# A two-layer relational graph convolution: eight loop products of layer 1 moved behind its last basis products

### What is the reference?

```python
def _rgcn_layer(h, basis, comp, loop_w, bias, src, dst, etypes, enorm):
    hsrc = h[src]
    coef = comp[etypes]
    msg = jnp.zeros_like(hsrc)
    for b in range(basis.shape[0]):
        msg = msg + coef[:, b:b + 1] * (hsrc @ basis[b])
    msg = msg * enorm
    agg = jax.ops.segment_sum(msg, dst, num_segments=h.shape[0])
    return agg + bias + h @ loop_w
...
h0 = jnp.maximum(_layernorm(x, axis=-1), 0.0)
h = jax.nn.relu(_rgcn_layer(h0, basis1, comp1, loop_w1, bias1, ...))
h = jax.nn.relu(_rgcn_layer(h, basis2, comp2, loop_w2, bias2, ...))
h = h + h0
return x + layernorm(h) * ln_g + ln_b
```

### Which lines change?

For the last eight tiles of layer 1 (ET - 8 to ET - 1) the loop product is no longer made inside the tile. Three of them are made behind the last tile's last basis product and ahead of the sum of its equal rows, the other five behind that sum; they alternate between the banks psT[1] and psM[1]. The split rows of the first six of these tiles stay until then in free halves of hiA, loA, hiB and loB and in the place of the second loop weight in loop_hi and loop_lo; the split of that weight moves from tile 4 of layer 1 (ScalarE) and the end of layer 1 (VectorE) to tiles 1 and 3 of layer 2. ScalarE copies the eight products to free slots of xg, five of the copies between the splits of the second layer's basis matrices. One more trip of layer 1's loop on TensorE and VectorE is unrolled.

```diff
+    ND = 8
+    LATE_HEAD = 3
+        def rows_hi(l, t):
+            i = t - (ET - ND) if isinstance(t, int) else -1
+            if l == 1 or i < 0 or i >= ND - 2:
+                return None
+            return [hiA[:, i % 2, D:W2], hiB[:, i % 2, D:W2], loop_hi[:, 1, i % 2, :]][i // 2]
...
+        def late(l, t):
+            return l == 0 and isinstance(t, int) and ET - ND <= t < ET
+        def pre_bank(t):
+            return psM[1] if late(0, t) and t % 2 == 1 else psT[1]
+        def late_pre(t):
+            i = t - (ET - ND)
+            return xg[:, 2 + i // 4, i % 4 * D:(i % 4 + 1) * D]
...
# SyncE
-                if t > 0:
+                if 0 < t <= ET - ND:
                     sp.wait_ge(e[0]["pre"], t)
                     sp.dma_start(tile_rows(t - 1), pe_t[:, (t - 1) % TE]).then_inc(e[0]["pe"][(t - 1) % TE], 16)
...
+            for t in range(ET - ND, ET):
+                sp.wait_ge(e[0]["pre"], t + 1)
+                sp.dma_start(tile_rows(t), late_pre(t)).then_inc(s_late, 16)
...
# TensorE: loop_product(t, s)
-                    after(pe, el["pre"], t)
+                    after(pe, el["pre"], t - 1 if late(0, t) and t > ET - ND else t)
+                    o = pre_bank(t)[:, 0:D]
+                    if late(0, t):
+                        pe.wait_ge(e[0]["comb"], CH * (ET - 1) + 2)
...
                 if l == 1:
                     pe.wait_ge(e[0]["magg"], ET)
-                    pe.wait_ge(e[0]["pre"], ET)
...
+                                    if l == 1 and b == 1 and isinstance(t, int) and t == 0:
+                                        pe.wait_ge(e[0]["pre"], ET)
...
-                            if l == 0 and b == 0 and ran(t, ET):
+                            if l == 0 and b == 0 and ran(t, ET) and not late(l, t):
                                 loop_product(t, k % 2)
...
+                            if l == 0 and b == 3 and isinstance(t, int) and t == ET:
+                                for i in range(LATE_HEAD):
+                                    loop_product(ET - ND + i, i % 2)
                             if b == (1 if last_tile else 3) and ran(t - 1, ET):
                                 if not (l == 1 and isinstance(t, int) and t == ET):
                                     combine_duplicates(t - 1, (k - 1) % 2)
-                looped(pe, -1, ET // TE + 1, 2, edges)
+                looped(pe, -1, ET // TE + 1, 3 if l == 0 else 2, edges)
+                if l == 0:
+                    for i in range(LATE_HEAD, ND):
+                        loop_product(ET - ND + i, i % 2)
# ScalarE
                     for b in range(NBK):
                         split_basis(1, b)
+                        if LATE_HEAD + b < ND:
+                            keep_pre(ET - ND + LATE_HEAD + b)
...
+                    if l == 0 and t == ET:
+                        for i in range(2):
+                            keep_pre(ET - ND + i)
                     if t > 0 and t != ET - 1 and not (l == 1 and t == ET):
                         hi_msg(t - 1)
-                    if l == 0 and t < ET:
+                    if l == 0 and t < ET and not late(0, t):
                         keep_pre(t)
+                    if l == 0 and t == ET:
+                        for i in range(2, LATE_HEAD):
+                            keep_pre(ET - ND + i)
...
-                    if l == 0 and t == 4:
+                    if l == 1 and t == 1:
+                        act.wait_ge(e[0]["wm"], ET)
                         split_loop(1)
# VectorE
+                        if l == 1 and isinstance(t, int) and t == 3:
+                            split_loop(1)
...
-                looped(dve, 0, ET // TE + 1, 2, edges)
-                if l == 0:
-                    split_loop(1)
+                looped(dve, 0, ET // TE + 1, 3 if l == 0 else 2, edges)
```

More of the change, by code:

```diff
@@ L137, in rgcn_kernel, with rows_lo, hi_rows, lo_rows @@
         pe_t = xg[:, 7].rearrange("p (s d) -> p s d", s=TE)
+        def rows_hi(l, t):
[3 more added lines that the diff above has]
+            return [hiA[:, i % 2, D:W2], hiB[:, i % 2, D:W2], loop_hi[:, 1, i % 2, :]][i // 2]
+        def rows_lo(l, t):
+            i = t - (ET - ND) if isinstance(t, int) else -1
+            if l == 1 or i < 0 or i >= ND - 2:
+                return None
+            return [loA[:, i % 2, D:W2], loB[:, i % 2, D:W2], loop_lo[:, 1, i % 2, :]][i // 2]
+        def hi_rows(l, t, s):
+            own = rows_hi(l, t)
+            return hiA[:, s, 0:D] if own is None else own
+        def lo_rows(l, t, s):
+            own = rows_lo(l, t)
+            return loA[:, s, 0:D] if own is None else own
+        def late(l, t):
[5 more added lines that the diff above has]
+            return xg[:, 2 + i // 4, i % 4 * D:(i % 4 + 1) * D]
         magg20 = basis_raw[:, :, :].rearrange("p k n -> p (k n)").rearrange("p (s d) -> p s d", s=MR)
@@ L172, in rgcn_kernel @@
         s_dve_go = sem("s_dve_go")
+        s_late = sem("s_late")
         s_src = sem("s_src")
@@ L369, in _ @@
             assert done1 == NG and done2 == NG
-            sp.wait_ge(e[0]["pre"], ET)
-            sp.dma_start(tile_rows(ET - 1), pe_t[:, (ET - 1) % TE]).then_inc(e[0]["pe"][(ET - 1) % TE], 16)
             for i in range(TE):
-                sp.wait_ge(e[0]["pe"][i], 16 * len(range(i, ET, TE)))
+                sp.wait_ge(e[0]["pe"][i], 16 * len(range(i, ET - ND, TE)))
             def load_pre(t):
@@ L397, in _ @@
                     load_stat_x(1, t // 2 + 1)
+                if t + TE == ET - 20:
+                    sp.wait_ge(s_late, 16 * ND)
                 if t + TE < ET:
@@ L598, in loop_product @@
                         pe.wait_ge(s_loop_lo, 1)
-                    after(pe, el["pre"], t)
+                    after(pe, el["pre"], t - 1 if late(0, t) and t > ET - ND else t)
+                    o = pre_bank(t)[:, 0:D]
+                    if late(0, t):
+                        pe.wait_ge(e[0]["comb"], CH * (ET - 1) + 2)
+                    hi, lo = hi_rows(0, t, s), lo_rows(0, t, s)
                     n = 0
                     for kh in range(KH):
-                        for h, w in ((hiA, loop_hi), (hiA, loop_lo), (loA, loop_hi)):
-                            last = pe.matmul(psT[1][:, 0:D], h[:, s, kh * P:(kh + 1) * P], w[:, 0, kh, :],
+                        for h, w in ((hi, loop_hi), (hi, loop_lo), (lo, loop_hi)):
+                            last = pe.matmul(o, h[:, kh * P:(kh + 1) * P], w[:, 0, kh, :],
                                              start=(n == 0), stop=(n == 3 * KH - 1))
@@ L624, in edges @@
                                 else:
+                                    if l == 1 and b == 1 and isinstance(t, int) and t == 0:
+                                        pe.wait_ge(e[0]["pre"], ET)
                                     after(pe, el["comb"], CH * (t - 1) + 2 * b)
                                 n = 0
+                                hi, lo = hi_rows(l, t, k % 2), lo_rows(l, t, k % 2)
                                 for kh in range(KH):
-                                    for h, w in ((hiA, basis_hi), (hiA, basis_lo), (loA, basis_hi)):
-                                        last = pe.matmul(psM[b][:], h[:, k % 2, kh * P:(kh + 1) * P],
+                                    for h, w in ((hi, basis_hi), (hi, basis_lo), (lo, basis_hi)):
+                                        last = pe.matmul(psM[b][:], h[:, kh * P:(kh + 1) * P],
                                                          w[:, kh, b * W2:(b + 1) * W2],
@@ L768, in keep_pre @@
                 def keep_pre(t):
[L769 to L772, removed]
+                    act.wait_ge(e[0]["wm"], t + 1)
+                    if late(0, t):
+                        act.activation(late_pre(t), pre_bank(t)[:, 0:D], ACT.Copy
+                                       ).then_inc(e[0]["pre"], 1)
+                    else:
+                        if t >= TE:
+                            act.wait_ge(e[0]["pe"][t % TE], 16 * (t // TE))
+                        act.activation(pe_t[:, t % TE], psT[1][:, 0:D], ACT.Copy).then_inc(e[0]["pre"], 1)
                 def hi_msg(t):
@@ L782, in hi_e @@
                     if l == 0:
-                        after(act, el["wm"], t - 1)
-                    act.activation(hiA[:, t % 2, 0:D], psT[0][:, 0:D], ACT.Relu).then_inc(el["hi"], 1)
+                        after(act, el["wm"], min(t - 1, ET - ND))
+                    act.activation(hi_rows(l, t, t % 2), psT[0][:, 0:D], ACT.Relu).then_inc(el["hi"], 1)
                 def magg_e(t):
@@ L820, in _ @@
                         split_basis(1, b)
+                        if LATE_HEAD + b < ND:
+                            keep_pre(ET - ND + LATE_HEAD + b)
+                    for i in range(LATE_HEAD + NBK, ND):
+                        keep_pre(ET - ND + i)
                     act.wait_ge(n_sum[0], 4)
@@ L989, in lo_e @@
                     dve.wait_ge(el["hi"], t + 1)
```

(2 more changed lines are left out.)

### Where does the old version spend its time?

The page is one execution under the profiler, slowest core; times in us unless marked ns, Lnnn a source line. Parts: engine busy times, 40 slices in busy tenths (PEclk is TensorE's granted clock), DMA queues, the critical chain, the costliest instruction groups (busy, mean ns, idle before and its releaser), DMA issues.

```text
span 2315.1 us, 50013 instructions
## 1 busy us (share of the span) xinstructions
PE 2258.6 (98%) x13524; PEld 1993.8 (86%) x13524; DVE 1936.4 (84%) x5819; ACT 1138.3 (49%) x2664; POOL 1275.9 (55%) x996
## 2 busy tenths in 40 slices
PE   6999999999999979999999999999999999999997
PEld 5787888888888868888888888889999999999997
DVE  6787887778887777777777777779999999999999
ACT  4333333333333322222222222237888888888886
POOL 3223665544444334444444444436888888888887
PEclk9999999999999989999999999999999999999999
DMA  9998787766543334444444445446878777887884
GB/s 346 388 402 237 222 233 216 219 211 214 164 119 88 76 78 91 91 89 90 90 89 91 91 91 145 90 89 236 278 275 285 276 277 282 281 275 280 286 276 160
DMA packets 187649, 452.42 MB, mean 195 GB/s; under 512 B 23864, under 2 KB 95320, under 8 KB 187560
## 3 DMA queue, kind: packets, MB, share of 16 engines
q1 hardware_dynamic: 134568, 396.21, 48.9%
q0 software_dynamic: 50272, 52.68, 15.0%
q10 hardware_dynamic: 2720, 2.62, 0.4%
HBM read 259.02 MB, written 192.42 MB: 195 GB/s over the span
## 4 chain that ended last, share of the span: by engine, by line
PE 31%; DVE 24%; issue 8%; DMA 1%; DVEq 0%; ACT 0%; POOLq 0%; SPq 0%; ACTq 0%
PE psM L629 29%; DVE cst L1216 6%; DVE dst_row L1190 6%; DVE psM L1181 5%; DVE dst_row L1199 3%; DVE psS L1225 2%; PE psT L579 1%; DVE loB L915 1%; DVE loA L915 1%; DVE cnr L1207 1%; PE psS L592 1%; PE psS L590 0%; DMA agg<-magg,sidx 0%; DVE cnr L1210 0%; DVEq L242 0%
## 5 line engine op out<-in xcount | busy, mean ns | idle before, releaser
L1018 DVE SCALAR_TENSOR_TENSOR xg<-psM,cw,xg 128x256 f32<-128x256 f32 x1568 | 684.7, 478 | 313.3 <-PE psM L629 311.4
L629 PE MATMUL psM<-basis_hi,hiA 128*128 128x512 f32 x1960 | 790.1, 403 | 7.2 <-DVE loA L915 7.2
L629 PE MATMUL psM<-basis_lo,hiA 128*128 128x512 f32 x1960 | 769.3, 393 | 0.0
L629 PE MATMUL psM<-basis_hi,loA 128*128 128x512 f32 x1960 | 768.7, 392 | 0.0
L498 POOL DMA_INDIRECT agg<-magg,sidx x136 | 217.1, 1596 | 526.6 <-ACT magg L796 473.3
L629 PEld LDWEIGHTS psM<-basis_hi,loA 128*128 128x128 f32 x1960 | 369.4, 188 | 84.0
L629 PEld LDWEIGHTS psM<-basis_hi,hiA 128*128 128x128 f32 x1960 | 369.7, 189 | 71.7 <-ACT basis_hi L721 4.5
L629 PEld LDWEIGHTS psM<-basis_lo,hiA 128*128 128x128 f32 x1960 | 371.7, 190 | 61.5
L765 ACT ACTIVATE xg<-psM,cw 128x256 f32<-128x256 f32 x392 | 165.0, 472 | 343.8 <-DVE xg L1144 230.0
L556 POOL TENSOR_TENSOR xg<-dst_row,xg 128x512 f32<-128x512 f32 x194 | 252.1, 1299 | 124.7 <-DVE dst_row L1199 124.6
L549 POOL TENSOR_TENSOR xg<-xg,b_bc 128x512 f32<-128x512 f32 x196 | 253.7, 1295 | 8.1 <-issue 8.1
(11 more groups left out here) (102 smaller groups left out, 4365.0 us busy)
## 6 DMA issues: line engine op xcount, KB each, us to landing
xg<-in_x_dram SPq DMA_DIRECT2D x196, 512.0 KB, 5.5
agg<-agg_init SPq DMA_DIRECT2D x194, 512.0 KB
basis_raw<-agg SPq DMA_DIRECT2D x98, 512.0 KB, 6.5
dst_row<-agg SPq DMA_DIRECT2D x98, 512.0 KB, 4.1
out_dram<-xg SPq DMA_DIRECT2D x97, 512.0 KB, 4.8
pre_e<-xg SPq DMA_DIRECT2D x98, 128.0 KB
xg<-pre_e SPq DMA_DIRECT2D x98, 128.0 KB, 3.4
dst_row<-in_dst_dram SPq DMA_DIRECT2D x10, 625.0 KB, 12.4
```

The lines of the kernel that those rows point to most:

```text
L629: last = pe.matmul(psM[b][:], h[:, k % 2, kh * P:(kh + 1) * P], w[:, kh, b * W2:(b + 1) * W2], start=(n == 0), stop=(n == 3 * KH - 1))
L1018: dve.scalar_tensor_tensor(out=acc[:, s, j], in0=psM[b][:, j * D:(j + 1) * D], scalar=cw[:, s, n + 2:n + 3], in1=acc[:, s, j], op0=ALU.mul ...
```

### How fast was the old version?

| what | value |
|---|---|
| time, median of 3 runs (lowest to highest) | 2323.07 us (2321.76 to 2324.3) |
| the profiled execution's own time | 2317.06 us |
| its span in the profile | 2315.1 us |
| granted TensorE clock, mean (1 is full speed) | 0.992 |
| busy share PE / PEld / DVE / ACT / POOL | 98% / 86% / 84% / 49% / 55% |

### What was predicted before the run?

The prediction took TensorE to bound the edge stages, with a 12.8 us gap at the turn to layer 2. It summed 2323.1 - 5.7 + 0.3 - 0.5 = 2317.2 us, with a range of 2313.6 to 2320.4 us.

### Faster or slower?

The edit hardly moved the run time (-0.36%).

| kernel | median us (runs) | before, same chip (runs) | ratio to before, 95% interval |
|---|---|---|---|
| changed | 2313.45 (7) | 2323.89 (7) | 0.9964 [0.9953, 0.9975] |
| changed, timed again | 2315.70 (12) | 2322.14 (23) | 0.9972 [0.9962, 0.9982] |

By the ratios, which are not the quotients of the two medians, the change made the kernel faster by 0.36% and, timed again, by 0.28%. Single runs scatter: 2314.16 to 2324.61 us before, 2307.89 to 2319.69 us after.

What follows compares the result with a forecast made beforehand.

Steps and rivals of the forecast that it cites:

- 8 x 0.71 = 5.7: End of layer 1: without eight loop products of 0.71 us each, its last basis product should end 5.7 us earlier.
- The counter-case: Edge stages: VectorE's shorter tile or ScalarE's copies between splits become the limit, for about 2320 us; no separate chance given.
- The granted clock: Start of layer 2: the clock falls to 1.2 GHz again; avoiding it would gain about 2.5 us, 0.5 us counted.
- The price of about 2.5 us: Start of layer 2: about 2.5 us more would be gained if the fall to the low clock were avoided.
- The price in the turn: Between layers 1 and 2: 0.3 us added for late stores sharing the DMA engines with the scatter and the gather.

### Why was the prediction right where it was, and which terms were off?

**The main cause.** Eight loop products were taken out of a stage that TensorE fills and put into a gap in which it waits. The last eight tiles of layer 1 take 58.75 us and not 64.55, in every profile with the eight products out of them, and 64.55 us in every profile with them in. That is 5.80 us for a forecast of 8 x 0.71 = 5.7. With four products moved the stretch fell by 2.84 us, half. Cut two tiles earlier, ahead of a loop trip that the change also unrolled and that shifts single tiles, the two are 5.92 and 2.96 us. The unrolled trip itself gives nothing: in the kernel with four products moved, the six tiles about it that keep their products take 48.32 us, as before. It is a gain and not a shift because layer 2's start hangs on a chain without TensorE's products in it: last sum, scatter, its landing, first gather. The scatter was issued 4.4 us behind the last basis product both before and after. With the late products left out altogether the kernel took 2314.77 us against 2315.70 with them, so the gap takes them at no cost that the time shows. The profile of that kernel is less clear: its turn was 1.1 to 1.8 us shorter and its last stage 1.3 to 1.5 us longer than with the products.

**VectorE as the next limit.** The counter-case was that VectorE, or the copies between the basis splits, would eat half of the gain. VectorE was busy for 50.4 us of the shortened 58.75 (86%, before 78%) while TensorE was busy for all of it, and the last basis split ended nearly 4 us ahead of layer 2's first transposes. ScalarE's five splits, with the copies between them, ended 9.5 us behind the last basis product against 8.4 before, 1.1 us later where about 2 had been estimated. Neither came to bind.

**The granted clock.** The forecast was that the clock falls all the same, with 0.5 us counted for the chance that it does not. It fell: layer 2 began with matmuls of 0.63 us, the 1.2 GHz level, behind an idle wait of 6.2 us (4.3 us had been estimated; the products ended where expected, the gather landed later). The price of about 2.5 us was sound: layer 2's first twelve basis products took 5.0 and 5.5 us, and twelve at the full clock take 2.77. Late products did shorten the stretch at the low clock, from 17.1 us with none in the gap to 13.7 with four and 10.2 with eight, but what they took off it lay in idle time. The 0.5 us did not come from there: from the first basis product of layer 2 to its first closing sum it took 10.5 and 11.2 us with the change, 10.2 and 11.2 us before.

**The price in the turn** was put at 0.3 us for the late stores. That is the step that was mis-sized. In the first pair of profiles the turn grew by 1.1 us; over all profiles it was 32.5 and 33.1 us with the change, and 31.4 to 32.7 us in the three with all products in their tiles, 0.8 us in the means, though the two ranges overlap. What is clear of them is the wait for the scatter. GpSimd waited 4.15 us from the scatter's instruction to the gather's in both profiles of the changed kernel, 2.94 and 3.02 us before, and 2.93 us with the eight stores put off until layer 2 had begun. With four products and four stores it was 3.37 us. So in the changed kernel the stores hold up the scatter's landing by 1.2 us. The Trainium skill, "DMA: Bandwidth & Descriptors", section "Issuing engines are not separate DMA queues", says that transfers started by SyncE and by GpSimd run on the same 16 DMA engines and interleave; the 4.15 and 2.93 us agree. It is not the stores alone: with the stores kept and the products left out the wait was 3.15 us. How the stores must fall beside the scatter to cost the full 1.2 us stays open.

**A term that was not in the sum.** The last stage, over the nodes, is 1.2 to 1.5 us shorter in all four profiles with late products (754.6 to 755.0 us against 756.2 and 756.1 before). It is 756.2 us again with the products left out, and 755.8 us with only the weight's split moved. Most of it is the landing of layer 2's last scatter, for which SyncE's first load of the table waits: GpSimd issues that scatter 2.95 us behind the last tile's closing sum in every profile, and the load starts 7.9 to 8.1 us behind that sum in the four profiles with late products and 8.7 to 9.3 us in the four without. Why the scatter lands sooner is not settled; no run isolated it.

**The sum.** -5.8 in the eight tiles, +0.8 in the turn, -1.2 in the last stage: 6.2 us, 0.27%, where 5.9 us were forecast. That the two lie so close is in part luck: the 1.2 us of the last stage, which the forecast did not hold, make up for 0.5 us more in the turn and for the 0.5 us counted for the clock, which did not come. The timed ratios, 0.9964 [0.9953, 0.9975] and 0.9972 [0.9962, 0.9982], both hold it. The first medians lie further apart, 10.4 us, and the tiles ahead of the last eight explain how that can be: they vary by over 4 us from profile to profile in both kernels (759.2 and 763.4 us before, 759.5 and 763.7 us with the change), because VectorE waits now for a load of x at 60 to 80 us, now for gathered rows at 200 to 220 us. The moved split of the second loop weight has no part in it: alone it gave 1.0002 [0.9993, 1.0011].

### What carries over to other kernels?

Work that nothing on the next stage's chain waits for can be moved out of a stage that its engine fills into a gap where that engine waits; the gain is its time at the stage's pace, read from two neighbouring starts. Ask then what the moved work sends through the gap: here its eight stores met the scatter that ends the gap. Where the time of single runs scatters more than the gain, cut the traces at the same events and compare stretch by stretch: 5.80 us stood out to 0.01 us in stretches, while whole runs varied by 10 us.

### What had not been expected of the hardware

The same indirect gather, GpSimd's first of layer 2, took 1.54 us as an instruction in one profile of the kernel before and 3.74 us in another, and 1.57 to 2.71 us elsewhere; together with the scatter's landing it moves the turn by more than a microsecond without any change of the program.

An early stall moved between two places from run to run, and the clock with it: the granted clock of the stretches at 60 to 80 us and at 200 to 220 us was 0.83 and 1.00 in one profile of the kernel before, 1.00 and 0.74 in the other.
